# Two kept pieces in place of four, a ring of ten slots and eight rounded-piece buffers, in a kernel of eight dense 4096x4096 products

### Which function is being tuned?

```python
def _L0_gnn_ref(X, H):                      # message layer
    msg = jnp.matmul(H.T, X)
    return msg * (1.0 / H.sum(axis=0))[:, None]

def _L1_gnn_ref(x, adj, weight):            # first convolution
    adj_hat = adj + jnp.eye(n)
    d = (adj_hat.sum(axis=1) + 1e-08) ** (-0.5)
    return relu(((d[:, None] * adj_hat * d[None, :]) @ x) @ weight)

def _L2_gnn_ref(H, A, W, b):                # second convolution
    A_t = A + jnp.eye(n)
    D = A_t.sum(axis=1) ** (-0.5)
    return relu((D[:, None] * A_t * D[None, :]) @ (H @ W.T + b))

def _L3_gnn_ref(u, v, A, A2, ...):          # A and A2 are both adj
    for _ in range(3):
        v = mlp(A @ u, uv weights and biases)     # three layers, leaky ReLU
        u = mlp(A2 @ v, vu weights and biases)
    return v
```

### What does the change do?

Three constants and the tuple of kept pieces change. Pieces 7 and 23 of each superchunk now pass through the ring; in passes 1 and 2 their identity is added by GpSimd. The kept buffer falls from 16 to 8 pieces, of which 3 in place of 11 are loaded during pass 0, and 5 as before at the start of pass 1. The ring grows from 7 to 10 slots and the `hi` buffers from 4 to 8; the `lo` buffers stay at 4.

```diff
-KEPT = (7, 15, 23, 31)
+KEPT = (15, 31)
 STREAMED = tuple(k for k in range(KT) if k not in KEPT)
-RING = 7
-HI = 4
+RING = 10
+HI = 8
 LO = 4
```

### What does the profiler show before the change?

The page is one execution under the profiler, slowest core; times in us unless marked ns, Lnnn a source line. Parts: engine busy times, 40 slices in busy tenths (PEclk is TensorE's granted clock), DMA queues, the critical chain, the costliest instruction groups (busy, mean ns, idle before and its releaser), DMA issues.

```text
span 1597.2 us, 23042 instructions
## 1 busy us (share of the span) xinstructions
PE 1580.4 (99%) x8268; PEld 1347.5 (84%) x8268; DVE 1267.0 (79%) x1584; ACT 1282.3 (80%) x1605; POOL 130.8 (8%) x117
## 2 busy tenths in 40 slices
PE   7999999999999999999999999999999999999998
PEld 7999996888788887888888888888888888888886
DVE  4202139999999999988988889988898888988986
ACT  6666687788887787788888788888788888888885
POOL 2200121211412203000000000000000000000000
PEclk9999999999999999999999999999999999999999
DMA  9999999998888998989999889898989998989995
GB/s 333 346 326 323 321 319 353 321 321 306 269 308 303 319 307 300 315 304 315 303 310 306 301 301 317 309 305 302 303 303 316 307 308 303 304 302 314 327 325 169
DMA packets 142675, 492.85 MB, mean 309 GB/s; under 512 B 15441, under 2 KB 23633, under 8 KB 142561
## 3 DMA queue, kind: packets, MB, share of 16 engines
q1 hardware_dynamic: 134160, 486.86, 88.7%
q10 hardware_dynamic: 7920, 3.93, 0.8%
q0 software_dynamic: 480, 0.59, 0.1%
HBM read 489.23 MB, written 2.10 MB: 308 GB/s over the span
## 4 chain that ended last, share of the span: by engine, by line
PE 80%; DVE 3%; issue 1%; DMA 1%; POOL 0%; ACT 0%; DVEq 0%
PE ps L869 24%; PE ps L856 24%; PE ps L859 24%; PE ps L941 2%; DVE lo L593 2%; PE ps L924 1%; PE ps L923 1%; PE ps L922 1%; DMA ring<-in_adj_t 1%; POOL ring L799 0%; PE ps L906 0%; PE ps L885 0%; PE ps L899 0%; PE ps L892 0%; DVE rows L536 0%
## 5 line engine op out<-in xcount | busy, mean ns | idle before, releaser
L593 DVE TENSOR_TENSOR lo<-ring,hi 128x1024 fp32r<-128x1024 f32 x784 | 950.2, 1227 | 124.2 <-ACT hi L383 88.2
L383 ACT ACTIVATE hi<-ring 128x1024 fp32r<-128x1024 f32 x784 | 824.3, 1060 | 207.2 <-PE ps L869 176.5
L856 PE MATMUL ps<-hi,h_lo 128*128 128x512 f32 x1792 | 560.3, 394 | 0.3 <-ACT hi L383 0.3
L869 PE MATMUL ps<-lo,h_hi 128*128 128x512 f32 x1792 | 554.9, 391 | 2.5 <-DVE lo L593 1.8
L859 PE MATMUL ps<-hi,h_hi 128*128 128x512 f32 x1792 | 552.6, 390 | 0.0
L869 PEld LDWEIGHTS ps<-lo,h_hi 128*128 128x128 f32 x1792 | 334.0, 188 | 78.8 <-DVE lo L593 10.5
L859 PEld LDWEIGHTS ps<-hi,h_hi 128*128 128x128 f32 x1792 | 336.4, 188 | 70.9
L856 PEld LDWEIGHTS ps<-hi,h_lo 128*128 128x128 f32 x1792 | 330.1, 188 | 64.2 <-ACT hi L383 0.7
L837 PE MATMUL ps<-kept,ring 128*128 128x129 f32 x2048 | 230.3, 276 | 9.0 <-ACT kept L331 9.0
L837 PEld LDWEIGHTS ps<-kept,ring 128*128 128x128 f32 x2048 | 230.2, 193 | 9.0 <-issue 9.0
L366 ACT ACTIVATE hi<-ring 128x1024 fp32r<-128x1024 f32 x128 | 134.9, 1054 | 67.8 <-DMA ring<-in_adj 63.9
(11 more groups left out here) (78 smaller groups left out, 566.2 us busy)
## 6 DMA issues: line engine op xcount, KB each, us to landing
ring<-in_adj_t SPq DMA_DIRECT2D x784, 512.0 KB, 4.9
ring<-in_adj SPq DMA_DIRECT2D x128, 512.0 KB, 5.2
kept<-in_adj_t SPq DMA_DIRECT2D x16, 512.0 KB, 6.8
out<-xs ACTq DMA_DIRECT2D x8, 256.0 KB, 5.0
xs<-in_x ACTq DMA_DIRECT2D x7, 256.0 KB, 6.9
xs<-in_x SPq DMA_DIRECT2D x1, 256.0 KB, 3.7
mw<-in_L_gnn_uv_W POOLq DMA_DIRECT2D x3, 64.0 KB, 5.1
h_next<-in_L_gnn_vu_W POOLq DMA_DIRECT2D x2, 64.0 KB, 5.3
```

The costliest lines, as they stand in the source:

```text
L383: eng.activation(hi[:, k % HI, :], piece_source(k, s, G), ACT.Copy).then_inc(hi_ready, 1)
L593: eng.tensor_tensor(lo[:, k % LO, :], piece_source(k, s, G), hi[:, k % HI, :].bitcast(F32), ALU.subtract).then_inc(lo_ready, 1)
L856: eng.matmul(acc(s % 2, h), b[:, k, :], hi[:, k % HI, h * BANK:(h + 1) * BANK], start=first, stop=False)
L869: op = eng.matmul(acc(s % 2, h), a[:, k, :], lo[:, k % LO, h * BANK:(h + 1) * BANK], start=False, stop=last)
```

### How long did it take before?

| | before |
|---|---|
| median of three runs | 1599.11 us |
| the profiled execution | 1599.15 us, span 1597.2 us |
| TensorE (PE) busy | 1580.4 us, 99% |
| VectorE (DVE) busy | 1267.0 us, 79% |
| ScalarE (ACT) busy | 1282.3 us, 80% |
| GpSimd (POOL) busy | 130.8 us, 8% |
| DMA | 492.85 MB, mean 309 GB/s |
| loads of ring<-in_adj_t | 784 of 512 KB |
| loads of kept<-in_adj_t | 16 of 512 KB |

### Faster or slower?

Change in run time: -0.36%.

| | before | after |
|---|---|---|
| median (lowest to highest, 6 runs each) | 1598.92 us (1598.6 to 1599.58) | 1593.55 us (1593.25 to 1594.11) |
| ratio after/before | | 0.9964, 95% interval 0.9954 to 0.9974 |
| profiled execution | 1599.15 us, span 1597.2 | 1593.5 us, span 1591.7 |
| DMA | 492.85 MB | 518.04 MB |

What follows compares the result with a forecast made beforehand. The prediction took TensorE to bound the passes the change touches. From 1599.1 us it took 2 us for identity work and 1 us at the turn, giving 1596.1, rounded up for traffic to 1596.3 us, between 1592.5 and 1600.5 us.

Steps and rivals of the forecast that it cites:

- TensorE bounds the passes, and deeper buffers find nothing to fill there: Mid-kernel, 1000 to 1200 us: TensorE busy for all 200 us, six products of a piece taking about 1.37 us.
- More traffic costs nothing: Loads: 30 pieces a superchunk for 28, 305 GB/s becoming 327; room, since 365 was reached; sum rounded up a little.
- The way to a slower kernel, a queue that saturates at 339 GB/s: Load queue: the ring runs empty for stretches, time ends near 1604 us; chance of slower 0.12.
- About 2 us for identity work that leaves TensorE: Pieces 7 and 23, passes 1 and 2: four cases of some 0.5 us go away, about 2 us saved.
- About 1 us at the turn from pass 0 to pass 1: Between 240 and 300 us: three more slots filled ahead and hi running further ahead gain 1 us.
- TensorE's idle time between 240 and 300 us, 2.3 us: Turn from pass 0 to pass 1: 2.3 us of TensorE idle time, of which 1 us was counted on.
- VectorE's 56 busy us of these 60: Turn, 240 to 300 us: VectorE busy for 56 of 60 us, so only 1 us of gain was counted on.
- The outcome held likeliest, within 0.2% of before: Whole kernel: time within 0.2% of before, chance 0.50, against 0.38 for faster and 0.12 for slower.

### Why was the prediction right in its bound and its direction, and small by half?

**TensorE bounds the passes, and deeper buffers find nothing to fill there: right for passes 3 to 7.** They take 957.48 us before and after.

**More traffic costs nothing: right in passes 3 to 7.** The prediction put the demand at 327 GB/s and held the queue good for it, since 365 had been reached; 329 GB/s were measured at a DMA share of 0.95, without a product lost. The way to a slower kernel, a queue that saturates at 339 GB/s, did not come: the stretch of 240 to 300 us moved 396 GB/s.

**About 2 us for identity work that leaves TensorE: a little too much.** These are the products that added the identity to kept pieces 7 and 23 in passes 1 and 2, four cases in all. With them left out and nothing else changed, the kernel before took 1.26 us less in passes 1 and 2 of its trace (1598.10 us, against 1598.82 for the kernel before on the same chip). Three of the four cases are worth 0.44 to 0.46 us each, a little under the forecast 0.5. The fourth, piece 7 at the turn, is worth nothing by itself, since TensorE would have waited there in any case, for the `lo` of that piece.

**About 1 us at the turn from pass 0 to pass 1: the step that failed.** The first superchunk of pass 1 (the first 32 pieces after pass 0) fell by 4.16 us, from 49.75 to 45.59 us in the two traces, and this is the main part of the gain. Its cause is an earlier start of the loads together with the deeper `hi`: with both taken back the kernel took 1597.86 us. That is 4.31 us more than the kernel after, out of a gain of 5.4 us, and 1.05 us less than before on the same chip. Ten slots let the loads of pass 1 begin three pieces of pass 0 earlier: 15.8 us ahead of the pass in place of 10.45 us, and three pieces of pass 0 take 3 x 1.79 = 5.36 us. With the first loads held back to the moments at which seven slots would have let them start, and nothing else changed, the superchunk went to 49.03 us and the kernel to 1596.72 us. With four `hi` buffers in place of eight it took 46.97 us and the kernel 1596.16 us; with both, 49.04 us and 1597.86 us, against 1593.55 us with neither. So the head start of the loads is worth 2.1 us of this superchunk with four `hi` buffers and 3.4 us with eight, for the deeper `hi` is what lets the head start be turned into finished pieces.

Two readings misled. First, the prediction took TensorE's idle time between 240 and 300 us, 2.3 us, as all that could be had. Where a product is delayed, the records of its neighbours cover most of the gap: a product is recorded as 0.39 us long though the next one starts 0.23 us later, and one that had to wait is recorded as 0.50 us. The timeline of TensorE in the kernel before, pieces 6 and 7 of pass 1 (start us, us; brackets: idle before and who ended it):

```profile
247.82 0.72 PE L856 MATMUL ps<-hi,h_lo 128*128 128x512 f32 x2 [0.27 <-ACT hi L383]
248.38 0.63 PE L859 MATMUL ps<-hi,h_hi 128*128 128x512 f32 x2
249.08 0.73 PE L869 MATMUL ps<-lo,h_hi 128*128 128x512 f32 x2
249.65 0.62 PE L856 MATMUL ps<-hi,h_lo 128*128 128x512 f32 x2
```

From 247.82 to 249.65 us is 1.83 us for piece 6, where an undelayed one takes 1.36: 0.47 us are lost, and no idle time is shown inside the piece, only 0.27 us ahead of it. By starts, 49.75 us against 32 undelayed pieces (one of 1.47 and 31 of 1.36, 43.6 us) and 0.45 us of identity left about 5.7 us to be had. The Trainium skill bears on this, on the page Perfetto Trace Analysis, section Identifying the Most-Contended Engine: matmul busy time is a poor measure of distance to the roofline, as matmuls are pipelined, and the busy time of weight loads is one of two that it puts in its place. These traces agree: at 240 to 300 us the matmuls' busy time rose by 1.6 us (57.68 to 59.30), that of the weight loads by 3.6 us (44.26 to 47.83).

Second, VectorE's 56 busy us of these 60 were read as proof that it could not be quicker there. It was no quicker (55.71 us after), but it started earlier, in a stretch where it had been idle. The timelines of VectorE, the first `lo` pieces, before and after:

```profile
237.35 2.50 DVE L593 TENSOR_TENSOR lo<-ring,hi 128x1024 fp32r<-128x1024 f32 x2 [3.37 <-ACT hi L383]
...
240.11 5.29 DVE L593 TENSOR_TENSOR lo<-ring,hi 128x1024 fp32r<-128x1024 f32 x4
```
```profile
233.07 2.62 DVE L593 TENSOR_TENSOR lo<-ring,hi 128x1024 fp32r<-128x1024 f32 x2 [3.38 <-ACT hi L383]
...
235.69 2.61 DVE L593 TENSOR_TENSOR lo<-ring,hi 128x1024 fp32r<-128x1024 f32 x2
241.69 2.59 DVE L593 TENSOR_TENSOR lo<-ring,hi 128x1024 fp32r<-128x1024 f32 x2 [3.39 <-PE ps L869]
```

After, four `lo` pieces stand ready when pass 1 begins at 239.95 us, and VectorE itself waits for TensorE. Before, one was ready at 239.12 us, and the seventh ended 1.20 us after its piece had begun, because its load was late: GpSimd, which adds the identity to this piece first, waited 3.17 us for it. After, it ended 2.11 us ahead. The message layer's small work on VectorE then uses the lead up: TensorE first waits for `lo` at the turn at piece 16 or 17, in place of piece 6, and from there both kernels lose the same.

**What was not forecast.** The deeper `hi` also gains where the loads are not early: with the loads held back in this way, passes 1 and 2 took 387.57 us with eight buffers and 389.04 with four, nearly all of the difference in the last two superchunks of pass 1 (0.77 us) and the last of pass 2 (0.55 us). By the starts it lies mostly at pieces 18 to 20, in the stretch of slots that the small work takes: in the last superchunk of pass 1 piece 18 took 1.70 us with four buffers and 1.37 us with eight. Why just these gain was not tested. Against these gains stands a loss of 0.83 us in pass 0 of the profiled execution, which is not the change's: it is told below.

**Range and sum.** The measured 1593.55 us lies within the range of 1592.5 to 1600.5 us because the range was wide, not because the sum was right. Of the 6.32 us that passes 1 and 2 lost in the traces, three superchunks with identity work account for 1.3 us (2 forecast), the first superchunk of pass 1 for 4.2 us (1 forecast), and the last superchunks of the two passes for 0.8 us (none forecast). The outcome held likeliest, within 0.2% of before, did not come.

What stays open: moving two kept loads behind piece 15 in the kernel before took 1.06 us off the first superchunk of its trace, but the time (1598.61 against 1598.82 us) cannot tell it from nothing. And the one traced execution of before may not be typical: the early rise of the clock told below made its pass 0 about 1 us shorter than in most of the traces, and yet it took 1599.15 us, more than the median of 1598.92. So its first superchunk of 49.75 us, and with it the 4.16 us, may be up to about 1 us longer than in other executions of the same kernel. That would also fit the medians, which differ by 5.4 us where passes 1 and 2 of the traces differ by 6.3; the 4.31 us above come from medians and do not hang on this trace.

### What carries over to other kernels?

A ring's depth can matter at one turn alone, where its next loads may start early and a helper engine has idle time just before a stretch in which it falls behind. To size such a place, take the starts of the bounding engine's work per piece, not its idle time, and look at the stretch ahead of the crowded one for time in which a lead can be built. Then follow the lead through every stage: early loads are worth less when the next buffer is too shallow to hold what is made of them.

### What did the runs show of the hardware?

TensorE's clock rises at different moments, and that moves the time by about 1 us. Windows at the start, before and then after:

```profile
12.00:14.00 2.00, 2.00 (x20) 2.00 (x20) 1.23 (x9) 2.00 (x4) 0.48 (x1) 1.00 1.04 391
```
```profile
12.00:14.00 2.00, 2.00 (x12) 2.00 (x11) 1.11 (x8) 2.00 (x4) 0.59 (x1) 1.00 1.03 389
```

Twenty products of pass 0 are open at some time in these 2 us before, twelve after. (The clock column stands at 1.00 in both, since the trace's record of the clock begins only with its rise; the lower level is read from the starts.) In both kernels TensorE is idle until 9 us (first product at 9.02 and 8.90 us) and then has products back to back, first one every 0.215 us, which is the 1.2 GHz level, and then one every 0.112 us, the 2.4 GHz level. The trace's record of full granted clock begins at 11.95 us before and 13.82 us after. Counted from the first product that is 2.93 and 4.91 us. So after ran 2 us longer at half speed, which cost about 1.0 us (from its first product to the start of pass 1, pass 0 took 230.10 us before and 231.05 us after); as its first product starts 0.12 us earlier, 0.83 us of this are left at the start of pass 1. It is no trait of the change: over all seven traces the rise lies between 11.95 and 14.58 us, 2.9 to 5.7 us after the first product, with early and late ones among the variants of either kernel. The Trainium skill, TensorE: Matmul & The Clock Gate, section What's actually happening, says that this moment varies, by half a microsecond to either side; the traces agree that it varies, but by more.
